# Macaron block: low halves of the hidden products on GpSimd, the shared expert begun per token group, loads reordered, zero products in front

**Profile.** The page is one execution under the profiler, slowest core; times in us unless marked ns, Lnnn a source line. Parts: engine busy times, 40 slices in busy tenths (PEclk is TensorE's granted clock), DMA queues, the critical chain, the costliest instruction groups (busy, mean ns, idle before and its releaser), DMA issues. The chain is left out here.

```text
span 498.6 us, 12246 instructions
## 1 busy us (share of the span) xinstructions
PE 453.1 (91%) x3935; PEld 317.5 (64%) x3935; DVE 419.2 (84%) x1151; ACT 298.6 (60%) x627; POOL 158.1 (32%) x205
## 2 busy tenths in 40 slices
PE   0799899999999798999999999986988999999996
PEld 0455555666666576779888888863645666666664
DVE  3678999999999964799999999964589999999996
ACT  3655555555556476687878777644745555555553
POOL 2258599800000244345546464534320000000000
PEclk9999999999999989999999999966999999999999
DMA  6000410000000000000000000000000000000002
GB/s 217 32 7 27 140 38 2 0 0 0 0 0 1 1 1 1 1 1 2 0 0 0 0 0 0 1 1 1 1 3 1 1 0 0 0 0 0 0 0 84
DMA packets 6703, 7.06 MB, mean 14 GB/s; under 512 B 818, under 2 KB 5170, under 8 KB 6676
## 3 DMA queue, kind: packets, MB, share of 16 engines
q1 hardware_dynamic: 6532, 6.33, 4.0%
q10 hardware_dynamic: 144, 0.39, 0.2%
HBM read 5.67 MB, written 1.05 MB: 13 GB/s over the span
## 5 line engine op out<-in xcount | busy, mean ns | idle before, releaser
L330 ACT ACTIVATE h_hi<-h 128x512 f16<-128x512 f32 x144 | 90.7, 630 | 132.7 <-DVE h L851 132.7
L851 DVE SCALAR_TENSOR_TENSOR h<-bank,gate_s 128x512 f32<-128x512 f32 x144 | 99.4, 690 | 32.1 <-ACT gate_s L325 27.5
L1226 PE MATMUL bank<-w_hi,h_hi 128*128 (+1 forms) x576 | 105.1, 219 | 13.3 <-DVE h_lo L857 6.7
L1240 PE MATMUL bank<-xt_hi,w_hi 128*128 128x512 f16 x288 | 111.8, 388 | 5.2 <-DVE xt_lo L773 4.2
L1241 PE MATMUL bank<-xt_hi,w_lo 128*128 128x512 f16 x288 | 111.7, 388 | 0.0
L1242 PE MATMUL bank<-xt_lo,w_hi 128*128 128x512 f16 x288 | 111.7, 388 | 0.0
L1226 PE MATMUL bank<-w_hi,h_lo 128*128 (+1 forms) x576 | 104.4, 219 | 0.0
L1226 PE MATMUL bank<-w_lo,h_hi 128*128 (+1 forms) x576 | 104.3, 219 | 0.0
L857 DVE TENSOR_TENSOR h_lo<-h,h_hi 128x512 f16<-128x512 f32 x128 | 92.5, 723 | 0.1
L840 DVE SCALAR_TENSOR_TENSOR x<-bank,wts,x 128x128 f32<-128x128 f32 x288 | 86.4, 342 | 2.0 <-POOL wts L573 1.4
L325 ACT ACTIVATE gate_s<-bank 128x512 f32<-128x512 f32 x144 | 83.6, 581 | 0.0
(11 more groups left out here) (166 smaller groups left out, 828.7 us busy)
## 6 DMA issues: line engine op xcount, KB each, us to landing
wf<-in_w_ffn SPq DMA_DIRECT2D x8, 384.0 KB, 3.4
x<-in_x SPq DMA_DIRECT2D x4, 256.0 KB, 4.7
out_dram<-x SPq DMA_DIRECT2D x4, 256.0 KB, 2.3
cst<-in_consts SPq DMA_DIRECT2D x1, 455.0 KB, 5.0
wf<-in_w_ffn ACTq DMA_DIRECT2D x1, 384.0 KB, 3.9
wqkvg<-in_w_qkvg SPq DMA_DIRECT2D x1, 256.0 KB
wslots<-in_w_slots SPq DMA_DIRECT2D x3, 64.0 KB
wo<-in_w_out SPq DMA_DIRECT2D x1, 64.0 KB
```

Source lines behind the costliest of these rows:

```text
L330: act.activation(h_hi[:, g, ih, :], h32[:, ih, :], ACT.Copy).then_inc(hhi_done, 1)
L851: nc.vector.scalar_tensor_tensor(h32[:, ih, :], up_ps[ih][:, :], HS / (XS * WS), gate_s[:, ih, :], ALU.mult, ALU.mult).then_inc(hmul_done, 1)
L1226: i = mm(dst, hp[:, g, ih, c * P:(c + 1) * P], wcols(wp, e, at, D), start=(k == 0), stop=(k == 3 * IH - 1))
L1240: mm(ps[:, :], wcols(w_hi, e, at, P), xt_hi[:, ts], start=True, stop=False)
```

**Old kernel.**

| what | value |
|---|---|
| time, median (lowest) | 499.41 us (498.94 us) |
| span of the profiled execution | 498.6 us |
| PE busy | 453.1 us (91%) |
| DVE busy | 419.2 us (84%) |
| ACT busy | 298.6 us (60%) |
| POOL busy | 158.1 us (32%) |
| low half h_lo on DVE | 128 of 144 halves, 723 ns mean |
| low half h_lo on POOL | 16 of 144 halves, 1164 ns mean |

**Reference program.**

```python
shared = jnp.einsum('bsi,hi->bsh', jax.nn.silu(jnp.einsum('bsh,ih->bsi', x, shared_gate)) * jnp.einsum('bsh,ih->bsi', x, shared_up), shared_down)
logits = jnp.einsum('bsh,eh->bse', x, router_w) + routing_bias
probs = jax.nn.sigmoid(logits)
scores, indices = jax.lax.top_k(probs, TOP_K)
scores = scores / jnp.sum(scores, axis=-1, keepdims=True)
...
g = jax.nn.silu(jnp.einsum('th,ehi->tei', xf, gate_w))
u = jnp.einsum('th,ehi->tei', xf, up_w)
combined = jnp.einsum('tei,eih,te->th', g * u, down_w, w)
return shared + combined.reshape(b, s, h)
...
x = x + 0.5 * _L0_ffn_ref(_layernorm(x, axis=-1), ...)
x = x + _L0_attn_ref(_layernorm(x, axis=-1), ...)
x = x + 0.5 * _L0_ffn_ref(_layernorm(x, axis=-1), ...)
```

**Patch.** All low halves but the last of each FFN go to POOL. The splitting of all experts' weights and of the attention's weights goes from POOL to ACT and DVE; the routing weights' last two steps go from POOL to DVE. The first group's token norm, turn and split are followed at once by the shared expert's products for it, and the turns and router products of the other groups stand between those products. The loads are reordered: identity alone first, the other constants late, the shared expert's weights on SP. PE begins with 26 products of zeros, and four more behind the first turn. POOL sets its constants at the start instead of behind the weights. ACT's and DVE's first FFN is unrolled; PE's is one loop over the routed experts.

```diff
-BY_ACT = 2
-BY_DVE = (1, 1, 2)
+BY_DVE = (2, 1, 2)
...
             sp.dma_start(x[:, 0:GT, :], x_d[0]).then_inc(x_loaded[0], 16)
-            sp.dma_start(cst[:, :], consts).then_inc(consts_loaded, 16)
-            sp.dma_start(wr[:, :], w_router).then_inc(router_loaded, 16)
-            sp.dma_start(rbias[:, :], router_bias).then_inc(router_loaded, 16)
-            for g in range(1, NG):
+            sp.dma_start(cst[:, 0:P], consts[:, 0:P]).then_inc(ident_loaded, 16)
+            sp.dma_start(x[:, GT:2 * GT, :], x_d[1]).then_inc(x_loaded[1], 16)
+            sp.dma_start(wf[:, 0, :], w_ffn[0]).then_inc(experts_loaded[0], 16)
+            for g in range(2, NG):
                 sp.dma_start(x[:, g * GT:(g + 1) * GT, :], x_d[g]).then_inc(x_loaded[g], 16)
             for e in range(1, E):
                 if e == WF:
...
-                    if e - WF <= BY_ACT:
-                        sp.wait_ge(elo_done, e - WF)
-                    else:
-                        sp.wait_ge(wscaled, e - WF - BY_ACT)
+                    sp.wait_ge(elo_done, e - WF)
                 sp.dma_start(wf[:, e % WF, :], w_ffn[e]).then_inc(experts_loaded[e], 16)
...
-            act.dma_start(wf[:, 0, :], w_ffn[0]).then_inc(experts_loaded[0], 16)
-
-            def split_first():
+            act.dma_start(wr[:, :], w_router).then_inc(router_loaded, 16)
+            act.dma_start(rbias[:, :], router_bias).then_inc(router_loaded, 16)
...
             def ffn(f):
-                if f == 0:
-                    for g in range(NG):
-                        step(f, 0, g, True)
-                        if g == 1:
-                            split_expert(1)
                 if f:
                     with act.Fori(1, E) as e:
                         for g in range(NG):
                             step(f, e, g, False)
                 else:
-                    for e in range(1, BY_ACT + 1):
+                    for e in range(1, E):
                         for g in range(NG):
                             step(f, e, g, False)
-                            if g == 1 and e < BY_ACT:
+                            if g == 1 and e < E - 1:
                                 split_expert(e + 1)
-                    with act.Fori(BY_ACT + 1, E - 1) as e:
-                        for g in range(NG):
-                            step(f, e, g, False)
-                    for g in range(NG):
-                        step(f, E - 1, g, False)
+                            if g == 3 and e == E - 4:
+                                split_projections()
+                            if g == 3 and e == E - 3:
+                                split_slots()
 
...
-            act.preload_act_table(ACT.Sigmoid)
+            act.preload_act_table(ACT.Silu)
             apply(0, 0)
             split_first()
+            high(0, 0)
             apply(0, 1)
-            high(0, 0)
+            split_router()
+            gate_part(0, 0, 0, True, 0)
+            high(0, 1)
+            hidden_high(0, 0, 0, True, 0)
+            gate_part(0, 0, 0, True, 1)
             apply(0, 2)
-            high(0, 1)
+            hidden_high(0, 0, 0, True, 1)
+            gate_part(0, 0, 1, True, 0)
+            high(0, 2)
+            hidden_high(0, 0, 1, True, 0)
+            gate_part(0, 0, 1, True, 1)
             apply(0, 3)
-            high(0, 2)
+            hidden_high(0, 0, 1, True, 1)
+            gate_part(0, 0, 2, True, 0)
             high(0, 3)
...
+            hidden_high(0, 0, 2, True, 0)
+            split_expert(1)
+            half(0, 0, 2, True, 1)
             scores(0)
+            half(0, 0, 3, True, 0)
+            half(0, 0, 3, True, 1)
             ffn(0)
             apply(1, 0)
...
-            pool.wait_ge(route_step, 8)
-            for e in range(BY_ACT + 1, E):
-                n = e - BY_ACT - 1
-                pool.wait_ge(experts_loaded[e], 16)
-                if n:
-                    pool.wait_ge(wlo_done, n)
-                nc.gpsimd.tensor_scalar(wsc[:, :], wf[:, e % WF, :], WS, None, ALU.mult).then_inc(wscaled, 1)
-                pool.wait_ge(wscaled, n + 1)
-                nc.gpsimd.tensor_copy(w_hi[:, e, :], wsc[:, :]).then_inc(whi_done, 1)
-                pool.wait_ge(whi_done, n + 1)
-                nc.gpsimd.tensor_tensor(w_lo[:, e, :], wsc[:, :], w_hi[:, e, :], ALU.subtract).then_inc(wlo_done, 1)
...
+            nc.gpsimd.memset(zero16[:, :], 0.0).then_inc(zeros_set, 1)
+            pool.wait_ge(zeros_set, 1)
...
+            for u in range(IH * SPF - 1):
+                rest_of(u, u // IH % NG, u % IH)
+                if u == IH * NG:
+                    nc.gpsimd.memset(ones32[:, :], 1.0)
+                    pool.wait_ge(ident_loaded, 16)
+                    nc.gpsimd.tensor_copy(ident16[:, :], ident).then_inc(ones_set, 1)
...
                     hidden(f, u, ih, f == 0 and e2 is None and g == 0)
-                    if not (e2 is None and g == 0 and ih == 0) and (rest_odd if ih else rest_even):
-                        rest_of(u - 1, (g - (ih == 0)) % NG, 1 - ih)
-                    if extras[ih]:
-                        extras[ih](f)
+                    for extra in extras[ih]:
+                        extra(f)
...
             def ffn(f):
                 if f == 0:
-                    step(f, 0, 0, None, (route_best, None), False, False)
...
+                    add_half(f, 0, 1, 0)
+                    hidden(f, 6, 0, False)
+                    route_best(f)
+                    add_half(f, 0, 1, 1)
+                    hidden(f, 7, 1, False)
+                    route_which(f)
+                    for e in range(1, E):
+                        for g in range(NG):
+                            if e == 1 and g == 2:
+                                routed(f, 8)
+                            extras = ((), ())
+                            if e == 1 and g == 0:
+                                extras = ((route_sum, route_inverse), (route_share, route_pick))
+                            if e == 1 and g == 1:
+                                extras = ((route_weigh,), (route_weights,))
+                            step(f, e, g, e - 1, extras)
+                            if g == 2 and e < E - 1:
+                                split_expert(e + 1)
+                            if g == 0 and e == E - 3:
+                                split_projections()
+                            if g == 0 and e == E - 2:
+                                scale_low_slots()
+                            if g == 1 and e == E - 2:
+                                stack_slots()
+                            if g == 2 and e == E - 1:
+                                moments(1, 0)
...
             moments(0, 0)
+            moments(0, 1)
             centre(0, 0)
-            moments(0, 1)
             centre(0, 1)
+            split_first()
+            low_part(0, 0)
             moments(0, 2)
+            split_router()
+            hidden(0, 0, 0, True)
+            low_part(0, 1)
+            centre(0, 2)
+            hidden(0, 1, 1, True)
             moments(0, 3)
-            centre(0, 2)
-            low_part(0, 0)
-            split_first()
+            hidden(0, 2, 0, False)
+            low_part(0, 2)
+            hidden(0, 3, 1, False)
             centre(0, 3)
-            low_part(0, 1)
-            low_part(0, 2)
+            add_half(0, 0, 0, 0)
+            hidden(0, 4, 0, False)
             low_part(0, 3)
+            add_half(0, 0, 0, 1)
+            hidden(0, 5, 1, False)
+            split_expert(1)
             route_z(0)
             ffn(0)
...
                 for at, ps, done in ((ih * P, gate_ps[ih], gate_done), (I + ih * P, up_ps[ih], up_done)):
                     mm(ps[:, :], wcols(w_hi, e, at, P), xt_hi[:, ts], start=True, stop=False)
+                    if f == 0 and isinstance(e, int) and e == 0:
+                        pe.wait_ge(wlo0_done, 1)
                     mm(ps[:, :], wcols(w_lo, e, at, P), xt_hi[:, ts], start=False, stop=False)
+                    if f == 0 and isinstance(e, int) and e == 0:
+                        pe.wait_ge(xt_lo_done, g + 1)
                     mm(ps[:, :], wcols(w_hi, e, at, P), xt_lo[:, ts], start=False, stop=True).then_inc(done, 1)
...
-                if f == 0:
-                    for e in range(1, BY_ACT + 1):
+                with pe.Fori(1, E) as e:
+                    if f == 0:
                         pe.wait_ge(elo_done, e)
-                        step(f, e, e - 1)
-                with pe.Fori(BY_ACT + 1 if f == 0 else 1, E - 1 if f == 0 else E) as e:
-                    if f == 0:
-                        pe.wait_ge(wlo_done, e - BY_ACT)
                     step(f, e, e - 1)
-                if f == 0:
-                    pe.wait_ge(wlo_done, E - 1 - BY_ACT)
-                    step(f, E - 1, E - 2)
...
-            pe.wait_ge(consts_loaded, 16)
+            pe.wait_ge(zeros_set, 1)
+            keep_busy(bank[0], 26)
+            pe.wait_ge(ident_loaded, 16)
```

(85 more changed lines are left out.)

66 lines of the change are left out of this document (22 added, 44 removed).

**After the run.** New time over old: 0.9874, so faster.

The changed kernel takes 492.61 us (median of 4, 492.43 to 493.11), the kernel before 499.41 us beside it. One of the four executions of the kernel before took 1611.71 us; it is left out of the 499.41 us and of the ratio, and with it the median is 499.80 us. The ratio is 0.9874, with a 95% interval of 0.9844 to 0.9904: 6.3 us faster, 4.8 to 7.8; the two medians lie 6.8 us apart. The forecast was 488 us. The profiled span is 490.5 us, against 498.6 before.

The account below looks back on a forecast made before the run. TensorE was taken as the limit in the middle of both FFNs (busy 20.00 of 20 us), the gain coming from the front and TensorE's waits. 499.4 - 5.5 - 4.5 - 1.5 = about 488 us, 8 times in 10 between 483 and 493.

Parts of the forecast that it names:

- Front: Up to the first routed expert: shared expert begun behind the first turn, loads reordered; net gain 5 to 6 us.
- stalls between token groups: Front: chain stalls between groups, now inside the shared expert, give back some 2 to 3 us of the 9.3 us.
- The products of zeros in front: Front: the warmed start returns about 2 us, half of the slow 4.
- Middle of the first FFN: TensorE's waits of 4.3 and 3.1 us: 4 to 5 us of these 7.4 taken back.
- 4.3 us for VectorE's low halves: Middle: TensorE waits 4.3 us for VectorE's h_lo; VectorE loses its low halves.
- one of 3.1 us: Middle: TensorE waits 3.1 us once for an addition said to hang on routing weights from GpSimd.
- Second FFN: At its start a routing wait of 1.4 us moves to VectorE: 1 to 2 us more with what hangs on it.
- The rival of contention: VectorE and GpSimd slow each other; at 2.05 us, 142 low halves cost 11 us, eating the gain: about 499 us.

**Why the prediction was right in direction and wrong in size.**

**The main cause.** The change made the kernel 1.3% faster (492.61 us, ratio 0.9874), not 2.3% as forecast. In the profiles, 2.7 us are won by the start of the first routed expert, ahead of which the shared expert starts 10.7 us earlier, and 2.1 us in the second FFN, where the low halves leave VectorE. The rest of the forecast was missed above all because GpSimd works in the order of its program: ahead of the first low half stood the root of the fourth token group (the inverse root for its layer norm), which waits for moments until 16.2 us, and 1.5 us of constants. TensorE stood idle for 4.6 us and then ran slow products (granted clock 0.68 from 20 to 30 us, between its levels of 1.2 and 2.4 GHz). A second root on GpSimd, behind the last-but-one low half, held VectorE for 1.4 us at the end of the first FFN. With just these two orders mended, the kernel took 487.56 us. That this is the forecast of 488 is luck in part: by the profiles, that kernel gains 7.4 us by the first routed expert (forecast 5.5), 0.8 in the middle (4.5) and 2.2 in the second FFN (1.5), and 3.4 us between the attention's start and the second FFN's second token group, where TensorE's products are the same.

**Front: forecast 5.5 us, measured 2.7.** The first routed expert starts at 35.03 us instead of 37.71. The forecast gave 2 to 3 us to stalls between token groups; the failed step is that number. Between the first expert product and the first routed expert TensorE waited 6.2 us (1.0 us in the kernel before; waits over 0.1 us), 4.6 of them for one low half, with slow products behind. The number was estimated without setting GpSimd's new list against the moment when the first low half is wanted. With the constants alone put off, the first routed expert starts at 31.52 us; with the root moved too, at 30.44 us, a gain of 7.3 us, more than forecast.

Three other terms belong here. The order of the loads: with both orders mended and the old order of loads, the first routed expert starts 2.8 us later, part of it by a lower clock. The products of zeros in front, forecast at 2 us: without them it starts only 0.6 us later. And ScalarE's switch from SiLU to sigmoid and back, two loads of 1.28 us, now falls between two halves of the shared expert; the forecast had not asked where the scores would come to stand. With both orders mended, a kernel that takes the scores with SiLU, and so leaves out the switch and gets other routing weights, starts its first routed expert another 1.5 us earlier and its attention 2.2 us. The Trainium skill, "ScalarE: Activation LUTs", section "What ACT_TABLE_LOAD costs", gives about 1283 ns for one such load, and about 1380 ns of drain with each switch; the trace agrees with the first at 1.28 us, but the second is not seen here: ScalarE is idle for 0.02 us ahead of each load and 0.01 us behind it.

**Middle of the first FFN: forecast 4.5 us, measured none.** From the first routed expert to the attention's first turn the kernel takes 138.9 us, before 138.7. The forecast took 4 to 5 us back out of two kinds of TensorE's waits: 4.3 us for VectorE's low halves, and one of 3.1 us that it laid to routing weights from GpSimd. The first kind did go, and the first three routed experts take 2.2 us less. The second was misread. In the kernel before it stands at the end of the stage, where GpSimd makes no routing weights and VectorE is busy almost without a break with a norm, the last low half and additions:

```profile
173.20 0.22 PE L1226 MATMUL bank<-w_hi,h_hi 128*128 128x128 f16 x1 [3.07 <-DVE x L840]
```

The change made this wait 4.1 us, since VectorE now waits for the misplaced root on the way, and the products behind it take 0.31 us instead of 0.22: the last routed expert with the stage's end takes 1.0 us more. The sixth and seventh routed expert take 16.5 and 16.4 us instead of 15.8: in the sixth VectorE now splits attention weights (0.25 and 0.69 us from 122.02 us on), in the seventh it prepares the slot weights (0.48 and 0.74 us). The forecast put nothing down for this work; that it costs most of these 1.3 us is read from the timeline and tested by no run.

With the root alone put before the last-but-one low half, the wait is 2.8 us and the stretch 136.1 us. With the two pieces in front moved too, the wait is the same, but slow products follow it again, the second routed expert is 0.6 us longer with the constants in it, and the stretch is 137.9 us. So 0.8 to 2.6 of the forecast 4.5 us were to be had by order.

**Second FFN: forecast 1.5 us, right in size, wrong in cause.** Made alone in the kernel before, this part is worth 1.6 us by the medians (ratio 0.9957, interval 0.9930 to 0.9984). The forecast named the wait for routing weights on GpSimd. Moving only these to VectorE gave nothing (1.0011, 0.9983 to 1.0038), so the gain needs the low halves moved. The likely way is that VectorE, rid of them, catches up behind its search for the top two: from 355 to 390 us it then waits 11.5 us for SiLU instead of 5.7. The low halves without the routing were not moved alone.

**The rival of contention did not come.** The forecast feared that VectorE and GpSimd slow each other. GpSimd's low halves take 1159 ns on average, before 1164; VectorE's h takes 690 ns in both kernels. It was the kernel before that suffered: VectorE's low half, which reads two operands from SBUF, took 0.68 us alone (the one at 54.99 us) and up to 2.10 us beside GpSimd's splitting of weights, where nine of its 128 took 0.77 us or more. Its timeline shows one of 1.77 us beside GpSimd's subtraction, and one of 0.68 us that overlaps the end of GpSimd's scaling:

```profile
47.47 2.38 POOL L588 TENSOR_SCALAR wsc<-wf 128x768 f32<-128x768 f32 x1 [0.16 <-POOL w_lo L592]
...
49.45 0.68 DVE L857 TENSOR_TENSOR h_lo<-h,h_hi 128x512 f16<-128x512 f32 x1
51.32 1.77 DVE L857 TENSOR_TENSOR h_lo<-h,h_hi 128x512 f16<-128x512 f32 x1
...
50.90 1.65 POOL L592 TENSOR_TENSOR w_lo<-wsc,w_hi 128x768 f16<-128x768 f32 x1
```

By the Trainium skill, "SBUF — State Buffer", section "Who interferes with whom", a VectorE instruction with two SBUF inputs contends with a GpSimd instruction that reads SBUF, one with at most one SBUF input, outside VectorE's 2-port performance modes, does not. The trace agrees for h and the additions to x, which read one operand from PSUM: they keep their 690 and 342 ns. For the low halves it agrees only in part, since the one at 49.45 us was not slowed although GpSimd's scaling reads SBUF too.

**What stays open.** The changed kernel is 2.5 us ahead at the attention's start and wins 2.1 us from the second group of the second FFN to the end, 4.6 in all; the ratio gives 6.3 us, the profiled spans 8.1. The rest lies between, where TensorE's products are the same. In the profiles of this study that stretch took 163.8 to 164.1 us where the granted clock in its last eighth was 0.90 to 0.92, and 166.0 to 167.3 us where it was 0.71 to 0.75; the profile of the kernel before is of the long kind, that of the changed kernel of the short. Both kinds were seen in kernels with both orders on GpSimd mended. Whether the change makes the short kind more frequent is not settled.

**What to carry to other kernels.**

When work moves to an engine that had been idle, its busy share says little: write its new program in order, put beside each entry the moment when its input is ready and its output is wanted, and look for entries that wait for something late ahead of something wanted early. A wait in a table of totals is first placed in time: the 3.1 us one here belonged to another stage than the change was aimed at. A cheap operation (here 0.2 us plus a root of 1.04 us, and some memsets) can hold the costliest engine for microseconds, and TensorE can pay again in slow products. The same holds for an engine that changes function tables: the place in the chain sets the price.

**What the runs showed of the hardware.**

Executions of one program differ by up to 7.4 us, the longest of a set at its lowest mean granted clock of TensorE: eleven of the kernel before ran from 497.69 us (clock 0.990) to 502.33 us (0.976). The mean clock does not tell all: two of another fifteen, both at 0.985, took 497.53 and 499.35 us. Effects of 1 to 2 us in one stage are then safer read at a moment in the trace than in the median of a few times.

The same wait of TensorE need not cost the same in slow products: behind 2.8 us of idle time at the end of the first FFN, the next 24 took 0.22 us each in one kernel (granted clock 1.00) and 0.31 us in another (0.50).

A multiplication of two 128x128 float32 tiles, both in SBUF, took 1149 ns on VectorE while GpSimd made a low half.
